# Splitting and reordering the first loads, and moving three small steps, in a two-layer fused kernel

### What is the reference?

```python
# layer 0: grouped conv1d (4 groups, 9 taps) + context row + bias
h = conv(x, weight) + einsum('nd,od->no', c, c_weight)[:, :, None] + bias[None, :, None]
x = x + h @ W.T + b + lora(h)            # rank chosen per row by a top-1 softmax gate
# layer 1: 1x1 conv whose kernel is mixed from 8 by a small network's softmax
out = einsum('boi,bih->boh', agg_w, x) + agg_b[:, :, None]
x = x + out @ W_base.T + b_base + experts(out)   # sparsemax over 8 low-rank experts
```

### Which lines change?

The filters (four groups) come in three transfers instead of two: group 0, group 1, groups 2 and 3. The first half of the first sample comes in two. The first block of weights is issued ahead of the second tile's sample. There is one warming product less. VectorE's split of tile 2's gated rows comes ahead of two other splits. In layer 1 the second tile's turn comes behind P4 instead of ahead of it, as it did in the last pair alone. In the last pair the first tile's low-rank product comes behind P6 instead of ahead of it, and VectorE reads P6's bank ahead of that product's.

```diff
-WARM = 7
+WARM = 6
...
-            half = FR_TAPS + GROUPS * P
-            sp.dma_start(first_in[:, FR_TAPS:half], front[:, FR_TAPS:half]).then_inc(s_taps[0], 16)
-            sp.dma_start(first_in[:, half:], front[:, half:]).then_inc(s_taps[1], 16)
+
+            for n, (a, b) in enumerate(((0, 1), (1, 2), (2, GROUPS))):
+                a, b = FR_TAPS + 2 * P * a, FR_TAPS + 2 * P * b
+                sp.dma_start(first_in[:, a:b], front[:, a:b]).then_inc(s_taps[n], 16)
             sp.dma_start(first_in[:, 0:FR_TAPS], front[:, 0:FR_TAPS]).then_inc(s_front, 16)
             sp.dma_start(blk[0][:, GROUPS * QX:], xblk[0][:, GROUPS * QX:]).then_inc(blk_loaded[0], 16)
+            load_w(0)
             sp.dma_start(blk[1][:, 0:GROUPS * QX], xblk[1][:, 0:GROUPS * QX]).then_inc(s_sample[1], 16)
-            for k in range(4):
+            for k in range(1, 4):
                 load_w(k)
...
-            act.dma_start(blk[0][:, 0:GROUPS * QX], xblk[0][:, 0:GROUPS * QX]).then_inc(s_sample[0], 16)
+            two = 2 * QX
+            act.dma_start(blk[0][:, 0:two], xblk[0][:, 0:two]).then_inc(s_sample[0], 16)
+            act.dma_start(blk[0][:, two:GROUPS * QX], xblk[0][:, two:GROUPS * QX]).then_inc(s_sample_rest, 16)
...
             t_sums(3)
-            for kc in (2, 3):
-                for i in (T1, T2, T4):
-                    split_t(i, kc)
+            for i in (T1, T2, T4):
+                split_t(i, 2)
+            split_t(T1, 3)
             split_ut(2)
+            for i in (T2, T4):
+                split_t(i, 3)
...
                 take(b_y, 3, g, took_p5)
+                if g == LAST:
+                    dve.wait_ge(p_done[P6], made(g))
+                    take(b_x, 1, g, took_u2)
                 dve.wait_ge(c11_done, g + 1)
...
-                dve.wait_ge(p_done[P6], made(g))
-                take(b_x, 1, g, took_u2)
+                if g < LAST:
+                    dve.wait_ge(p_done[P6], made(g))
+                    take(b_x, 1, g, took_u2)
...
-                    if T == 0 and n == 0 and g % 2 == 0:
-                        pe.wait_ge(s_taps[g // 2], 16)
+                    if T == 0 and n == 0 and g < len(s_taps):
+                        pe.wait_ge(s_taps[g], 16)
+                    if T == 0 and n == 0 and g == 2:
+                        pe.wait_ge(s_sample_rest, 16)
...
                         turn_pair(g)
-                    else:
+                    elif g < PAIRS:
                         turn_u(t2)
...
                 product_a(g, P4, b_w, A22, T4)
-                if g == LAST:
+                if g >= PAIRS:
                     turn_u(t2)
...
-                lora(t1, b_z, 0, BANK, c11_done)
-                if g < LAST:
+                if g < LAST:
+                    lora(t1, b_z, 0, BANK, c11_done)
                     mixture(t2 + 2, 0, b_m)
...
                     mixture(t2 + 2, 1, b_z)
+                else:
+                    lora(t1, b_z, 0, BANK, c11_done)
                 lora(t2, b_w, 0, BANK, c21_done)
```

More of the change, by code:

```diff
@@ L189, in build @@
         s_sample = [sem("s_sample0"), sem("s_sample1")]
-        s_taps = [sem("s_taps0"), sem("s_taps1")]
+        s_sample_rest = sem("s_sample_rest")
+        s_taps = [sem("s_taps0"), sem("s_taps1"), sem("s_taps2")]
         s_front, s_mlp, s_mixw = sem("s_front"), sem("s_mlp"), sem("s_mixw")
```

### What did one profiled run look like?

One profiled execution on the slowest core, in us unless ns is written; L12 is line 12 of the kernel. 1 busy time (PEld: TensorE's weight loads), 2 busy tenths in 40 slices (PEclk: granted clock), 3 DMA queues, 4 the chain that ended last, 5 costly groups with the idle time before them and its releaser, 6 DMA issues.

```text
span 502.4 us, 8251 instructions
## 1 busy us (share of the span) xinstructions
PE 496.9 (99%) x2911; PEld 459.7 (92%) x2911; DVE 360.0 (72%) x828; ACT 131.5 (26%) x272; POOL 143.3 (29%) x122
## 2 busy tenths in 40 slices
PE   9999999999999999999999999999999999999997
PEld 8999999999999999999998888898998989899885
DVE  3966998857676787767898967786747567675753
ACT  4732344312333123331252321121212111111200
POOL 1000010003443133432205462451526235152620
PEclk9999999999999999999999999999999999999999
DMA  8844205428476475746999552334314243440212
GB/s 315 323 138 170 95 1 158 148 96 260 161 240 200 174 233 190 228 158 220 373 411 337 233 189 84 126 111 134 133 64 168 84 128 104 133 140 22 105 43 84
DMA packets 41124, 84.32 MB, mean 168 GB/s; under 512 B 3803, under 2 KB 16475, under 8 KB 41084
## 3 DMA queue, kind: packets, MB, share of 16 engines
q1 hardware_dynamic: 31884, 61.16, 36.2%
q10 hardware_dynamic: 9200, 22.65, 12.2%
HBM read 58.82 MB, written 24.97 MB: 167 GB/s over the span
## 4 chain that ended last, share of the span: by engine, by line
PE 85%; DVE 4%; issue 0%; ACT 0%; DVEq 0%
PE b_p L1321 10%; PE b_x L1339 7%; PE b_x L1342 7%; PE b_x L1341 7%; PE b_p L1322 5%; PE b_y L1341 5%; PE b_y L1342 5%; PE b_y L1339 5%; PE b_m L1287 4%; PE b_m L1297 3%; PE b_w L1339 2%; PE b_z L1341 2%; PE b_w L1341 2%; PE b_z L1339 2%; PE b_z L1342 2%; PE b_w L1342 2%
## 5 line engine op out<-in xcount | busy, mean ns | idle before, releaser
L583 ACT CAST a_hi<-mixed 128x512 fp32r<-128x512 f32 x63 | 38.1, 620 | 170.3 <-DVE mixed L895 90.4
L1321 PE MATMUL b_p<-wp,a_hi 128*128 128x464 f32 (+1 forms) x224 | 72.6, 377 | 0.0
L529 POOL TENSOR_TENSOR xs<-xs,mixw_sb 128x512 f32<-128x512 f32 x28 | 36.9, 1328 | 116.2 <-DMA xs<-x_scratch 86.8
L907 DVE TENSOR_TENSOR s_lo<-mixed,s_hi 128x512 fp32r<-128x512 f32 x56 | 46.0, 845 | 24.3 <-ACT s_hi L595 24.3
L1322 PE MATMUL b_p<-wp,a_lo 128*128 128x232 f32 (+1 forms) x224 | 60.1, 268 | 0.0
L595 ACT CAST s_hi<-mixed 128x512 fp32r<-128x512 f32 x56 | 34.7, 620 | 85.2 <-POOL mixed L501 49.4
L900 DVE TENSOR_TENSOR a_lo<-mixed,a_hi 128x512 fp32r<-128x512 f32 x63 | 50.4, 827 | 8.6 <-ACT a_hi L583 8.1
L501 POOL TENSOR_TENSOR mixed<-mixed 128x512 f32<-128x512 f32 x13 | 17.5, 1345 | 117.2 <-DVE a_lo L900 117.2
L1321 PEld LDWEIGHTS b_p<-wp,a_hi 128*128 128x128 f32 x224 | 42.0, 188 | 5.2
L1013 DVE TENSOR_TENSOR xs<-b_x,xs 128x464 f32<-128x464 f32 (+2 forms) x52 | 33.1, 637 | 16.4 <-PE b_x L1342 13.8
L1322 PEld LDWEIGHTS b_p<-wp,a_lo 128*128 128x128 f32 x224 | 42.7, 191 | 0.7
(11 more groups left out here) (263 smaller groups left out, 1193.7 us busy)
## 6 DMA issues: line engine op xcount, KB each, us to landing
blk<-x_scratch SPq DMA_DIRECT2D x16, 512.0 KB, 3.9
xs<-in_x SPq DMA_DIRECT2D x30, 256.0 KB, 3.1
x_scratch<-xs SPq DMA_DIRECT2D x30, 256.0 KB, 4.4
blk<-in_xblk SPq DMA_DIRECT2D x14, 516.0 KB, 4.3
xs<-x_scratch SPq DMA_DIRECT2D x28, 256.0 KB, 2.7
out_dram<-xs SPq DMA_DIRECT2D x28, 256.0 KB, 2.1
w_raw<-in_wcat SPq DMA_DIRECT2D x8, 546.0 KB, 8.6
praw<-in_wcat ACTq DMA_DIRECT2D x8, 464.0 KB, 5.8
```

What stands on the lines that cost most here:

```text
L529: pool.tensor_tensor(x_rows, x_rows, bbase[:, a:b], ALU.add).then_inc(x_biased[q], 1)
L583: act.copy(a_hi[:, op, :, :], mixed[:, op, :, :]).then_inc(ahi_done[op], 1)
L907: dve.tensor_tensor(s_lo[:, i, :, :], mixed[:, S_AT[i], :, :], hi(s_hi[:, i, :, :]), ALU.subtract).then_inc(slo_done[i], 1)
L1321: pe.matmul(both, x_hi, wp[:, k, :, 0:PLAIN[l]], start=(k == 0), stop=False, skip_group_check=True)
```

### How long did it take before?

| what | value |
|---|---|
| time, median of 3 runs | 504.34 us (503.76 to 504.69) |
| the profiled execution | 504.13 us, span 502.4 us |
| TensorE matmul busy | 496.9 us (99%) |
| TensorE weight load busy | 459.7 us (92%) |
| VectorE, ScalarE, GpSimd busy | 360.0, 131.5, 143.3 us |
| granted TensorE clock, mean | 1.0 of full speed |

### What was predicted before the run?

The prediction took TensorE, busy 496.9 of 502.4 us, to set the time, so only gaps could be won back. Its terms, 0.4 + 0.2 + 0.4 + 0.2 = 1.2 us, took 504.34 to about 503.2 us, range 502.4 to 504.2.

### Faster or slower?

The kernel needs nearly the same time, 0.24% less.

The kernel takes 503.07 us, median of 22 runs, against 504.30 us before (22 runs): the ratio is 0.9976, 95% interval 0.9968 to 0.9984, so about 1.2 us faster. The profiled execution took 502.56 us, its span is 500.8 us. All medians here are of fast runs: a single run of the kernel before at 1746.29 us, and one of an experiment at 699.86 us with a lower granted clock, are left out of them.

The account below looks back on a forecast made before the run.

Parts of the forecast that it names:

- The start: First loads and warming: smaller first transfers land about half a microsecond sooner, TensorE then never waits for input; 0.4 us gained.
- what speaks against the gain: First loads: last filters issued about 0.4 us later, and products early after the warming may not run at their later speed.
- The early split: Middle, tile 2: VectorE's split of the gated rows two splits sooner takes away the 0.2 us wait on it.
- The turns: Second tile's turn moves behind a whole product, which can remove two "issue" waits of 0.8 us in all; 0.4 counted.
- The last pair: At the end, low-rank product behind P6, so VectorE has read the bank when P7 starts; 0.2 us gained.
- The slower side: Second sample lands after 9.6 us, context rows late: costs a microsecond, ends at 505.4 us; slower by over 0.2%: chance 0.08.

### Why was the prediction right in sum and wrong at the start?

The forecast was 503.2 us, range 502.4 to 504.2; 503.07 us was measured. **The main cause is not the reordered loads but three small moves that took TensorE's waits on VectorE away**: with only VectorE's early split changed the kernel took 503.73 us against 504.54 (ratio 0.9985, interval 0.9973 to 0.9997), with only the moves in layer 1 and the last pair 503.48 against 504.31 (0.9987, 0.9973 to 1.0001), and with only the start changed 504.38 against 504.54 (0.9998, 0.9985 to 1.0011). The second interval just includes 1, and the third leaves room for half a microsecond either way; the two moves of the second were not timed apart.

**The start, forecast 0.4 us, gave nothing that can be measured: this step failed.** It said that the half-sample and the first filters land half a microsecond sooner, that TensorE has no wait for input from there, and that the gain carries on. The first half holds: the first convolution's weight load starts at 3.69 us, before at 4.56. But a convolution needs all four groups, and the last filters, issued one transfer later, then end the wait: TensorE stood still until 5.45 us in the changed kernel and, in another execution with the same start and nothing else changed, until 6.07 us. The start of the first dense product shows what is left, in the profiled execution of each kernel:

| start of the kernel | first dense product at, us |
|---|---|
| as before | 11.41 (kernel before), 11.05 (only the moves in layer 1 and the last pair changed), 10.89 (only the early split changed) |
| as changed | 10.83 (whole change), 11.24 (only the start and the early split changed), 11.59 (only the start changed) |

The means are 11.12 and 11.22 us. So the 0.58 us by which the changed kernel's trace leads at this point is no more than two executions with the same start differ by. With the start as before it is not the landing of the first transfers that differs: the first convolution's weight loads begin at 4.56, 4.59 and 4.58 us in the three traces, but the 16 of them take 2.46, 2.07 and 1.91 us. These are the last two, and then one with the start as changed:

```profile
4.59 2.07 PEld L1291 LDWEIGHTS b_m<-first_in,blk 128*128 128x128 f32 x16 [0.47 <-DMA blk<-in_xblk]
4.58 1.91 PEld L1289 LDWEIGHTS b_m<-first_in,blk 128*128 128x128 f32 x16 [0.46 <-DMA blk<-in_xblk]
3.60 3.24 PEld L1296 LDWEIGHTS b_m<-first_in,blk 128*128 128x128 f32 x16
```

The loads start 0.21 us apart at first and 0.11 us apart later; the next convolution's 16 take 1.87 us. In the traces with the start as before the pace changes at 5.8, 5.0 and 4.7 us, which is where the trace's record of a granted clock of 1.0 begins (5.84, 5.06 and 4.72); until then TensorE had run the warming products, waited for the sample and begun the convolution. No clock is on record before that point; that it was the lower of the two levels (1.2 against 2.4 GHz) is argued from the pace. With the start as changed the record begins at 4.07, 6.29 and 5.99 us, in the order of the table: a convolution that starts sooner can run the longer at the slow pace, as the 3.24 us show. The prediction had this among what speaks against the gain, and gave it no price.

A smaller transfer also saves less than its share: 128 KB of filters took 2.8 us from issue to landing, 256 KB 3.7 us (medians in the lists of transfers), so half the bytes save 0.9 us and, as an estimate from these two sizes, 2 x 2.8 - 3.7 = 1.9 us do not shrink. The Trainium skill, "DMA: Bandwidth & Descriptors", section "Anatomy of one DMA — SWDGE (gpsimd) path", puts the fixed part of a transfer at about 2.0 us, for GpSimd's queue; the 1.9 us here, on SyncE's queue, agree. By the same section of the Trainium skill the part that grows with size (bytes / 436e9) would be 0.3 us for 128 KB, an estimate from its figure. Measured were 0.9 us, with other loads under way at the same time, and that is what counts.

**The early split, forecast 0.2 us, gives 0.44 us at its place in the trace: right in kind, too small.** The forecast took the wait of 0.18 us that PE shows. These are the lines of the kernel before around it, the product ahead, VectorE's split, and the low-rank part's weight load and first two products:

```profile
69.28 0.35 PE L1427 MATMUL b_w<-wb_hi,a_lo 128*128 128x432 f32 x1
69.47 0.29 DVE L920 TENSOR_TENSOR ut_hi<-b_u,ut_hi 64x128 fp32r<-64x128 f32 x1
...
69.81 0.19 PEld L1374 LDWEIGHTS b_x<-lb,ut_hi 128*128 128x128 f32 x1 [0.54 <-DVE ut_hi L920]
69.82 0.50 PE L1374 MATMUL b_x<-lb,ut_hi 128*128 128x512 f32 x1 [0.18 <-DVE ut_hi L920]
70.15 0.40 PE L1376 MATMUL b_x<-lb,ut_lo 97*128 97x512 f32 x1
```

The products start 0.54 us apart at the wait (69.28 to 69.82), and 0.33 us behind it (69.82 to 70.15). In the changed kernel the same steps are 0.19 us (68.70 to 68.89) and 0.24 us. That is 0.35 + 0.09 = 0.44 us: the idle time that PE shows leaves out a part of the gap, and the slower step behind it. The early split alone has the same jump, 0.45 us. How much of it lasts is shown by the time only: in all three traces with the early split the lead (an instruction's start in the kernel before, less its start in the other kernel) at the first turn of layer 1 is within 0.1 us of what it was at the first dense product (0.58 and 0.52 us in the whole change, 0.52 and 0.55 with the early split alone, 0.17 and 0.25 with the start and the early split). Traces without it drift as well: the one with only the moves in layer 1 and the last pair, whose layer 0 is that of before, goes from 0.36 us ahead to 0.66 behind.

**The turns, forecast 0.4 us of a wait of 0.8, give 0.75 us: too small as well.** Both waits belonged to the second tile's turn, and what they waited for was VectorE: `turn_u` waits for `utlo_done`, VectorE's read of the first tile's turn. The profile calls these waits "issue", but that read ends at 307.93 us and the turn's weight load starts at 308.00. The read, the second of the two turns before, and the P4 that follows it:

```profile
307.65 0.28 DVE L923 TENSOR_TENSOR ut_lo<-b_u,ut_hi 128x128 fp32r<-128x128 f32 x1
...
308.03 0.30 PE L1359 MATMUL b_u<-ident,u_sb 128*128 128x128 f32 x1 [0.39 <-issue]
...
308.08 0.46 PE L1339 MATMUL b_w<-wb_hi,a_hi 128*128 128x464 f32 x1
```

In the changed kernel P4 starts without a wait and the turn behind it:

```profile
306.85 0.45 PE L1352 MATMUL b_w<-wb_hi,a_hi 128*128 128x464 f32 x1
...
309.45 0.27 PE L1372 MATMUL b_u<-ident,u_sb 128*128 128x128 f32 x1
```

The changed kernel's lead over the kernel before goes from 0.55 to 1.14 us over this turn, and by about 0.03 us in each later pair. The same gain in layer 1's first pair is lost again before that pair's P6, which waits for VectorE in either kernel; so of two waits about one counts. From layer 1's first turn to its seventh pair the lead grows by 0.76 us in the whole change (0.52 to 1.28) and by 0.75 with only the moves in layer 1 and the last pair (-0.66 to 0.09). Some of that is chance: the same wait was 0.23 us instead of 0.39 with the early split alone, which leaves layer 1 as before.

**The last pair, forecast 0.2 us, gives 0.30 us** in both traces that have it (lead 1.28 to 1.58, and 0.09 to 0.39): the mechanism was right, and the size again lacked the slower step behind the wait (492.42 to 492.73 before, 0.31 us, against 0.21 after).

**A loss was not foreseen.** At the change of layers the lead falls from 0.89 us (at 245 us) to 0.52 in the whole change, and from 0.98 to 0.55 with the early split alone. ScalarE's line for the second half of layer 1's weights, in the whole change:

```profile
258.67 1.84 ACT L677 CAST wb_hi<-wb_raw 128x928 fp32r<-128x928 f32 x2 [4.19 <-DMA wb_raw<-in_wcat]
```

Before, it was at 256.70, and with the early split alone at 258.63: these weights were issued 0.9 us sooner and landed 2 us later, and VectorE's work and TensorE's low-rank product behind them wait. A late landing does not need a lead: two traces that were 0.7 us behind there, with only the first loads split and with only the moves in layer 1 and the last pair, have this line at 258.72 and 259.81, and lose nothing. So the loss shows where a lead of 0.9 us or more met late weights, in two traces; it was not tried by itself.

The early split, the turns and the last pair make 0.44 + 0.75 + 0.3 = 1.5 us, less what the change of layers takes; 1.2 us were measured. The forecast came to the same 1.2 us by 0.4 us too much at the start and too little in the three others: that its sum is right is luck. (Its terms make 503.14 us, not 503.2, which changes nothing.) The slower side, named as a second sample that lands too late behind the first weights, is not seen in the time: the start alone costs nothing that can be measured. Its profile shows a little of it: the second sample landed at 9.68 us, and the weight load stood idle for 0.25 us until it began that sample's convolution at 9.78.

### What carries over to other kernels?

Where one engine is busy 99% of the time, look for its few waits on another engine and move the work that ends them earlier, or their consumer behind work that is ready; three such moves of a few lines account for the 1.2 us here, as far as the times of the parts can tell. Price a wait by the distance of the products' starts across it and just behind it, not by the idle time shown. Before a lead at one point of a trace is booked as a gain, see how far two executions with the same code up to there differ: here by 0.5 us at 11 us, and by up to 1 us over layer 0.

### What did the runs show that was not expected?

- Kernels with the start as before reach the first dense product between 10.89 and 11.41 us; their first convolution starts within 0.03 us of the same time, and what moves the product is how soon that convolution's weight loads go from 0.21 to 0.11 us apart. With a kernel of 500 us that is a tenth of a per cent.
- Splitting the first loads without moving the first weights forward let those weights land at 9.73 us instead of 8.46, and the time was 504.55 us, that of before within its interval: in this one profile, a transfer more at the head of a queue was paid by the ones behind it.
- One warming product less and the first weights ahead of the second sample, without the smaller first transfers, took 506.44 us (ratio 1.0043, 1.0030 to 1.0057). Its cause is open.
